# Adaptive layer norm block: first-batch preparation, modulation row transfers and value products regrouped

## What was changed

Three things. Batch 0: the modulation matmul is cut in 256 columns (shift and scale of the first norm) and the other 512, and the first norm uses the 256 at once, ahead of the rest of the modulation work; K and V of batch 0 go to PSUM banks of their own (`first_k, first_v = t_ps[0][:, 0, :], t_ps[1][:, 0, :]`) without waiting for the residual before them, and their second and third bf16 parts are made by VectorE instead of GpSimd. The modulation rows of DRAM are broadcast in two transfers, the nearer one (batches 0 and 1) issued behind the replicas of the first head group, the rest behind those of the other groups. The value products of all four key tiles are issued in step 3.

```diff
@@ -226,6 +226,7 @@
         late_ps = s_ps[1][:, 0, 0:NT * E].rearrange("p (t e) -> p t e", e=E)
         count_ps = s_ps[3][:, 0, 0:E]
         slot_sums = s_ps[2][:, 0, 0:2 * MAX_TILES].rearrange("p (s n) -> p s n", s=2)
+        first_k, first_v = t_ps[0][:, 0, :], t_ps[1][:, 0, :]
         x_ps, y_ps = s_ps[0][:, 0, 0:P], s_ps[1][:, 0, 0:D]
 
 
@@ -382,13 +385,14 @@
             sp.dma_start(gate_sb[:, :], gate).then_inc(s_weights_in, 16)
             sp.dma_start(x_all[:, SEQ:].rearrange("p (t d) -> p t d", d=D),
                          x_rows[SEQ:, :].rearrange("(t p) d -> p t d", p=P)).then_inc(s_x_rest_in, 16)
-            sp.wait_ge(s_const_dve, 15)
+            sp.wait_ge(s_mod_first, 2)
+            sp.wait_ge(s_const_dve, 13)
             sp.dma_start(mod_scr, mod[:, :]).then_inc(s_mod_stored, 16)
-            sp.wait_ge(s_mod_stored, 16)
             mod_line = mod_scr.rearrange("(o b) m -> o (b m)", o=1)
 
-            sp.dma_start(mod_rows[:, 2 * D:], mod_line[:, 2 * D:].broadcast_to([P, BATCH * MOD - 2 * D]))\
-                .then_inc(s_mod_rest_in, 16)
+            def mod_rest(c0, c1, done):
+
+                sp.dma_start(mod_rows[:, c0:c1], mod_line[:, c0:c1].broadcast_to([P, c1 - c0])).then_inc(done, 16)
 
             def keep(par, name, parts, scr, b):
 
@@ -424,6 +428,10 @@
                                           (slice(GH, HEADS), s_qk_rep_in["q"], s_qk_rep_in["k"])):
                 stack_q(0, 0, heads, q_done)
                 stack_k(0, 0, heads, k_done)
+                if heads.start == 0:
+                    sp.wait_ge(s_mod_stored, 16)
+                    mod_rest(2 * D, 2 * MOD, s_mod_near_in)
+            mod_rest(2 * MOD, BATCH * MOD, s_mod_rest_in)
 
             def batch(b, par, kind):
                 for g in range(GROUPS):
@@ -563,8 +571,6 @@
                 pool.tensor_tensor(part[2], max_rest[:, :], part[1], ALU.subtract).then_inc(s_max_split, 1)
 
             modulate("ln1", 0, h1[:, :, :], SA)
-            split("q", q_parts, q_rest, 0)
-            split("k", k_parts, k_rest, 0)
 
             def batch(b, par, kind):
                 for g in range(GROUPS):
@@ -573,6 +579,8 @@
                     if has(kind, g, 1):
                         split_max(n - 1, (g - 1) % 2)
                     if g == 0 and kind in (FIRST, MID):
+                        if isinstance(b, int) and b == 1:
+                            pool.wait_ge(s_mod_rest_in, 16)
                         modulate("ln1", b + 1, h1[:, :, :], SA)
                     if g == 1 and kind in (FIRST, MID):
                         split("q", q_parts, q_rest, b + 1)
@@ -584,7 +592,7 @@
                     if g == 3 and kind != FIRST:
                         modulate("ln2", b - 1, h2[:, :, :], SB)
 
-            pool.wait_ge(s_mod_rest_in, 16)
+            pool.wait_ge(s_mod_near_in, 16)
             pool.wait_ge(s_weights_in, 5 * 16)
             batches(pool, batch)
 
@@ -646,24 +654,24 @@
                 act.wait_ge(s_gate_mm, met(b - 2))
                 act.copy(h_t[:, :], misc).then_inc(s_ht_out, 1)
 
-            def high(name, parts, b):
+            def high(name, parts, b, src=misc):
                 act.wait_ge(s_qk_mm[name], b + 1)
                 act.wait_ge(s_qk_stored[name], met(b * PARTS * 16))
-                act.copy(parts[:, 0, :], misc).then_inc(s_qk_high[name], 1)
-
-            def v(b, par):
+                act.copy(parts[:, 0, :], src).then_inc(s_qk_high[name], 1)
+
+            def v(b, par, src=misc):
                 act.wait_ge(s_v_mm, b + 1)
                 if not (isinstance(b, int) and b < 2):
                     act.wait_ge(s_pv_mm, met((b - 1) * GROUPS))
                 act.copy(v_aug[par][:, :, :, 0:HD].rearrange("p t h d -> p (t h) d"),
-                         misc.rearrange("p (a d) -> p a d", d=HD)).then_inc(s_v_out, 1)
+                         src.rearrange("p (a d) -> p a d", d=HD)).then_inc(s_v_out, 1)
 
             act.wait_ge(s_first_mm, 1)
             act.copy(mod_rows[:, 0:2 * D], misc[:, 0:2 * D]).then_inc(s_first_out, 1)
             ht(0)
             high("q", q_parts, 0)
-            high("k", k_parts, 0)
-            v(0, 0)
+            high("k", k_parts, 0, first_k)
+            v(0, 0, first_v)
 
             def exp(n, slot, u):
                 heads, kt = T_UNITS[u]
@@ -820,36 +828,46 @@
                 ins.then_inc(s_ln_centred[ln], 1)
 
             dve.wait_ge(s_x_in, 16)
-            norm_stats("ln1", 0)
-
-
+            norm_halves("ln1", 0)
+            norm_sums("ln1", 0)
             dve.wait_ge(s_mod_mm, 1)
-            half = MOD // 2
-            dve.tensor_copy(mod[:, 0:half], s_ps[0][0:BATCH, 0, 0:half]).then_inc(s_const_dve, 1)
-            dve.tensor_copy(mod[:, half:MOD], s_ps[1][0:BATCH, 0, 0:half]).then_inc(s_const_dve, 1)
-            dve.wait_ge(s_const_dve, 6)
+            dve.tensor_copy(mod[:, SA], s_ps[0][0:BATCH, 0, SA]).then_inc(s_mod_first, 1)
+            dve.tensor_scalar(mod[:, CA], s_ps[0][0:BATCH, 0, CA], 1.0, None, ALU.add).then_inc(s_mod_first, 1)
+            norm_moments("ln1", 0)
+            norm_var("ln1", 0)
+
+
+            dve.wait_ge(s_first_out, 1)
+            centre("ln1", "ln2", 0, 0, CA)
+            dve.wait_ge(s_mod_mm, 2)
+            dve.tensor_copy(mod[:, 2 * D:MOD], s_ps[1][0:BATCH, 0, 0:MOD - 2 * D]).then_inc(s_const_dve, 1)
+            dve.wait_ge(s_const_dve, 5)
             for i, s in enumerate((GA, GB)):
                 dve.scalar_tensor_tensor(size_tmp[:, i, :], mod[:, s], -1.0, mod[:, s], ALU.mult, ALU.max)\
                     .then_inc(s_const_dve, 1)
                 dve.tensor_scalar(sign_tmp[:, i, :], mod[:, s], 0.0, 2.0, ALU.is_ge, ALU.mult)\
                     .then_inc(s_const_dve, 1)
-            for s in (CA, CB):
-                dve.tensor_scalar(mod[:, s], mod[:, s], 1.0, None, ALU.add).then_inc(s_const_dve, 1)
-            dve.wait_ge(s_const_dve, 12)
+            dve.tensor_scalar(mod[:, CB], mod[:, CB], 1.0, None, ALU.add).then_inc(s_const_dve, 1)
+            dve.wait_ge(s_const_dve, 10)
             dve.tensor_scalar(size_tmp[:, :, :], size_tmp[:, :, :], ADA_FLOOR, None, ALU.max)\
                 .then_inc(s_const_dve, 1)
-            dve.wait_ge(s_const_dve, 13)
+            dve.wait_ge(s_const_dve, 11)
             for i, s in enumerate((GA, GB)):
                 dve.scalar_tensor_tensor(mod[:, s], sign_tmp[:, i, :], 1.0, size_tmp[:, i, :], ALU.subtract, ALU.mult)\
                     .then_inc(s_const_dve, 1)
-            def resid(name, parts, rest, b):
+            def resid(name, parts, rest, b, src=misc):
 
                 dve.wait_ge(s_qk_high[name], b + 1)
                 dve.wait_ge(s_qk_split[name], met(b))
-                dve.tensor_tensor(rest[:, :], misc, parts[:, 0, :], ALU.subtract).then_inc(s_qk_resid[name], 1)
-
-            dve.wait_ge(s_first_out, 1)
-            centre("ln1", "ln2", 0, 0, CA)
+                dve.tensor_tensor(rest[:, :], src, parts[:, 0, :], ALU.subtract).then_inc(s_qk_resid[name], 1)
+
+            def first_split(name, parts, rest):
+
+                dve.wait_ge(s_qk_resid[name], 1)
+                dve.tensor_copy(parts[:, 1, :], rest[:, :]).then_inc(s_qk_split_chain[name], 1)
+                dve.wait_ge(s_qk_split_chain[name], 1)
+                dve.tensor_tensor(parts[:, 2, :], rest[:, :], parts[:, 1, :], ALU.subtract)\
+                    .then_inc(s_qk_split[name], 1)
 
 
             def ones(par):
@@ -857,7 +875,9 @@
 
             ones(0)
             resid("q", q_parts, q_rest, 0)
-            resid("k", k_parts, k_rest, 0)
+            first_split("q", q_parts, q_rest)
+            resid("k", k_parts, k_rest, 0, first_k)
+            first_split("k", k_parts, k_rest)
             ones(1)
 
 
@@ -948,8 +968,8 @@
                                 norm_moments("ln1", b + 1)
                                 norm_var("ln1", b + 1)
                             if u == 3:
-                                if kind == FIRST:
-                                    dve.wait_ge(s_mod_rest_in, 16)
+                                if isinstance(b, int) and b < 2:
+                                    dve.wait_ge((s_mod_near_in, s_mod_rest_in)[b], 16)
                                 centre("ln1", "ln2", b + 1, b - 1, CA)
                         if u == 4 and g == 1 and kind in (FIRST, MID):
                             resid("q", q_parts, q_rest, b + 1)
@@ -1103,13 +1123,14 @@
         @block.tensor
         def _(pe):
             pe.wait_ge(s_silu_done, 1)
-            half = MOD // 2
-            pe.matmul(s_ps[0][0:BATCH, 0, 0:half], silu_c[:, :], wmod_sb[:, 0:half], start=True, stop=True)
-            pe.matmul(s_ps[1][0:BATCH, 0, 0:half], silu_c[:, :], wmod_sb[:, half:MOD], start=True, stop=True)\
+            pe.matmul(s_ps[0][0:BATCH, 0, 0:2 * D], silu_c[:, :], wmod_sb[:, 0:2 * D], start=True, stop=True)\
                 .then_inc(s_mod_mm, 1)
 
-            pe.wait_ge(s_const_dve, 15)
```

(29 more changed lines are left out.)

## The program it belongs to

```python
x = L0_attn_x                                    # 8 batches of 512 tokens, 128 features; all f32
mod = (_silu(L0_c) @ L0_wmod).reshape(L0_c.shape[0], 6, 1, -1)
sa, ca, ga, sb, cb, gb = (mod[:, i] for i in range(6))      # shift, scale, gate of each half
ga = (2 * (ga >= 0) - 1) * jnp.maximum(jnp.abs(ga), 0.25)   # gb likewise
h = _layernorm(x, axis=-1) * (1 + ca) + sa
x = x + ga * _L0_attn_ref(h, Wq, Wk, Wv, Wo)     # causal attention, 16 heads of 8
h = _layernorm(x, axis=-1) * (1 + cb) + sb
x = x + gb * _L0_ffn_ref(h, gate_kernel, w0, w1, wo)        # top 2 of 8 experts, F = 512, gated by silu
return x
```

## The kernel as it stood

| what | value |
|---|---|
| median of three runs | 778.43 us (776.56 to 780.45) |
| profiled execution, its own time | 779.58 us |
| its span in the trace | 777.7 us |
| mean granted TensorE clock | 0.949 of full speed |
| busy: TensorE, VectorE, ScalarE, GpSimd | 640.5, 435.5, 352.3, 306.9 us |
| 0 to 50 us: TensorE, VectorE busy | 20.67, 25.80 us |
| 140 to 420 us: TensorE, VectorE, ScalarE busy | 267.27, 217.45, 176.42 us |
| 140 to 420 us: ScalarE's exponentials waiting for the shifted scores | 100.9 us |
| 140 to 420 us: VectorE's row maxima waiting for the scores | 44.7 us |

### Profiler output for the unedited kernel

How to read it: one execution, slowest core, us unless ns; L and a number is a source line. 1 busy time by engine, 2 the same in 40 slices (tenths; PEclk the granted TensorE clock), 3 DMA queues, 4 the chain that set the end, 5 groups by cost and what they waited for, 6 DMA issues and landing times.

```text
span 777.7 us, 16147 instructions
## 1 busy us (share of the span) xinstructions
PE 640.5 (82%) x4356; PEld 348.7 (45%) x4357; DVE 435.5 (56%) x1721; ACT 352.3 (45%) x820; POOL 306.9 (39%) x533
## 2 busy tenths in 40 slices
PE   3367999999989999999998169999998998979820
PEld 1123455455444454454444146555555555545510
DVE  5475879788767887878866633322222222222227
ACT  1024666666646665666664024333333333333332
POOL 4231233323333232332120115655556665555635
PEclk9998999999989999999999569999999999999965
DMA  7626043340503406042000640111111111101156
GB/s 258 155 68 142 5 104 77 76 106 24 144 19 77 103 23 144 16 108 73 3 16 2 217 131 30 33 34 34 34 34 31 34 34 34 34 27 34 34 152 186
DMA packets 38395, 56.10 MB, mean 72 GB/s; under 512 B 6984, under 2 KB 30536, under 8 KB 37056
## 3 DMA queue, kind: packets, MB, share of 16 engines
q1 hardware_dynamic: 33792, 46.05, 22.6%
q0 software_dynamic: 4544, 9.32, 4.0%
HBM read 39.79 MB, written 15.16 MB: 71 GB/s over the span
## 4 chain that ended last, share of the span: by engine, by line
PE 46%; issue 17%; POOL 16%; DMA 9%; DVE 6%; ACT 3%; POOLq 2%; SPq 0%; ACTq 0%; DVEq 0%
PE pv_ps L1181 11%; PE t_ps L1167 11%; PE s_ps L1153 8%; POOL work L603 7%; POOL y_scr L614 4%; DMA rep<-max_t 4%; DMA work<-h_scr,token_now 3%; PE t_ps L1169 3%; PE misc_ps L1123 2%; PE pv_ps L1229 2%; POOL token_now L600 2%; POOL pair_now L611 2%; DVE rep L1095 1%; PE misc_ps L1208 1%; PE misc_ps L1277 1%
## 5 line engine op out<-in xcount | busy, mean ns | idle before, releaser
L928 DVE CUSTOM_DVE_ANT_0 masked_s<-s_ps,mask_s 128x256 bf16<-128x256 f32 (+3 forms) x512 | 227.0, 487 | 79.3 <-PE s_ps L1153 73.9
L673 ACT ACTIVATE work<-t_ps 128x512 f32<-128x512 f32 (+2 forms) x384 | 197.6, 529 | 131.9 <-PE t_ps L1169 131.1
L1167 PE MATMUL t_ps<-rep 75*128 75x256 bf16 (+3 forms) x512 | 143.4, 306 | 17.5 <-DMA rep<-max_t 8.1
L1153 PE MATMUL s_ps<-rep 72*128 72x256 bf16 (+3 forms) x512 | 135.7, 311 | 13.1 <-issue 10.6
L1071 DVE COPY work<-misc_ps 128x256 f32<-128x256 f32 x71 | 30.1, 424 | 168.5 <-PE pv_ps L1335 168.5
L1169 PE MATMUL t_ps<-mask_t,ident_b 128*128 128x128 bf16 x512 | 103.4, 221 | 0.0
L1167 PEld LDWEIGHTS t_ps<-rep 75*128 75x128 bf16 x512 | 49.1, 98 | 104.6 <-ACT work L673 71.3
L1181 PE MATMUL pv_ps<-work,v_aug 128*9 128x512 f32 (+3 forms) x1024 | 94.5, 442 | 0.0
L614 POOL DMA_INDIRECT y_scr<-work,pair_now x71 | 70.7, 996 | 56.3 <-POOL pair_now L611 52.0
L603 POOL DMA_INDIRECT work<-h_scr,token_now x71 | 70.3, 991 | 53.5 <-POOL token_now L600 52.7
L1343 PE MATMUL s_ps<-rep,work 128*128 x568 | 81.1, 286 | 0.6 <-DVE work L1071 0.6
(11 more groups left out here) (176 smaller groups left out, 801.5 us busy)
## 6 DMA issues: line engine op xcount, KB each, us to landing
rep<-q_scr SPq DMA_DIRECT2D x21, 384.0 KB
rep<-k_scr SPq DMA_DIRECT2D x7, 1152.0 KB
rep<-in_L_ffn_w SPq DMA_DIRECT2D x2, 2048.0 KB, 11.7
rep<-y_scr SPq DMA_DIRECT2D x16, 256.0 KB, 5.3
q_scr<-split_area SPq DMA_DIRECT2D x24, 128.0 KB, 2.4
k_scr<-split_area SPq DMA_DIRECT2D x24, 128.0 KB, 8.2
mod_rows<-mod_scr SPq DMA_DIRECT2D x1, 2944.0 KB, 9.3
h_scr<-h SPq DMA_DIRECT2D x8, 256.0 KB, 2.4
```

Of the source, the lines that this page charges most:

```text
L673: act.activation(probs[:, slot, heads[0]:heads[-1] + 1, KT_AT[kt]:KT_AT[kt] + KT_W[kt]], t_ps[u % T_BANKS][:, 0, 0:len(heads) * KT_W[kt]] ...
L928: ins = dve.tensor_tensor_reduce(masked_s[:, u % S_BANKS, i * w:(i + 1) * w], s_ps[u % S_BANKS][:, 0, i * w:(i + 1) * w], mask_s[:, SEQ - ...
L1153: ins = pe.matmul(at, q_rep[par][0:PROD, hd, qt * P:(qt + 1) * P], k_rep[par][0:PROD, hd, 0:w], start=True, stop=True)
L1167: pe.matmul(at, k_rep[par][0:ROWS, hd, kt * P:(kt + 1) * P], q_rep[par][0:ROWS, hd, kt * P:SEQ], start=True, stop=True)
```

## A guess before measuring

TensorE was taken to set the pace through the attention loop, with ScalarE and VectorE waiting for it. From 778.4 us, 10 for the value products and 4 for the start gave 764.4, stated as 766 for partial absorption, range 758 to 774.

## Measured

Run time went down by 0.67%.

The changed kernel took 774.13 us (median; 767.64 to 788.67), the kernel before 778.51 us in the same comparison. The ratio is 0.9933 with a 95% interval of 0.9904 to 0.9962: about 5 us faster, where 12 were forecast. The median lies 0.13 us above the range of 758 to 774 us. In every comparison here the median is over all executions and the ratio leaves out the slow ones (788.67 us, and 785.77 us of the kernel before), so the ratio isn't the quotient of the two medians (0.9944).

What follows compares the result with a forecast made beforehand.

Steps and rivals of the forecast that it cites:

- What one burst saves: Attention loop, TensorE: one burst pays the value products' fixed part once instead of four times, 0.66 us less per head group.
- the forecast's own terms: Value products on TensorE: about 0.22 us for each set of four heads plus 0.22 us per 128 columns.
- What of that is net: Attention loop: 0.45 us net per head group, after ScalarE gives back an estimated 0.2 us.
- ScalarE's share: Steps ahead of the burst must follow ScalarE's 0.60 us exponentials with two score banks: an estimated 0.2 us given back.
- That 22 of the 32 groups keep it: Attention loop: 22 of 32 head groups counted as keeping the net 0.45 us, 10 us in all.
- The replica transfers: Attention loop: with VectorE's residual and norm work, they bind some of the 32 groups; 22 were counted for the saving.
- The start: Batch 0: last split about 6 us earlier; larger replicas behind 655 KB of modulation rows cost 2 us, so 4 remain.
- The strongest way to the other side: Loop: burst starves ScalarE and VectorE about 2.4 us; 0.4 us lost per group, kernel 787 us; slower given 0.07.

## Afterwards

### Why the prediction was wrong

The measured gain is 5 us (ratio 0.9933) where 12 were forecast, because the loop gave back the burst's saving. The main cause: TensorE's time was not what ended last in most of the groups. (A batch goes through attention in four groups of heads; the burst is the value products of a group issued in its step 3 alone, where they were spread over steps 1 to 4.) In the first and second group of a batch TensorE was held by a PSUM bank that VectorE freed late; between the third and the fourth it was held by the transfer of the row maxima, behind the replicas of Q and the stores of K; and a longer wait there is at times followed by a stretch at the half TensorE clock, worth several groups' savings. With both holds taken away, by moving two small VectorE operations one step ahead and by leaving out most of two of Q's three replicas, the kernel took 760.54 us with the burst and 774.44 us without: the burst is worth 13.9 us there. With both holds in place it was worth 4 to 5 us: 774.13 us against 777.72 with the new start alone, ratios to the kernel before of 0.9933 and 1.0001.

- **What one burst saves** was said to be 0.66 us of TensorE time per head group, the fixed part of three sets of value products. Right: the four sets took 2.34 us in one go, where the forecast's own terms give 3.06 spread and 2.40 in a burst.
- **What of that is net**, after ScalarE's share, was said to be 0.45 us. Right in size, but only where nothing else binds: 0.33 to 0.52 us per group once both holds were out, 0.32 us in the third groups of the changed kernel as it is.
- **That 22 of the 32 groups keep it** was the step that failed. The count rested on a view of the loop in which TensorE is busy almost all the time, not on what ends the wait in each group. It comes to 1.2 us a batch; the medians of the four groups' intervals together shrank by 0.7 us (45.56 to 44.90), and with both holds out the burst made them 1.9 us shorter (45.12 to 43.26). Measured from one transposition of the row maxima on TensorE (step 6 of each group) to the next, a first group of a batch went from 11.08 to 11.06 us, a second from 11.25 to 11.13. There this transposition needs the PSUM bank that VectorE empties after the row maxima of step 4. In the second groups the burst in step 3 puts those scores behind 2.34 us of value products; in the first groups that waited VectorE came to them late by itself, 0.5 us after they were there, straight from its norm work. With the two VectorE operations ahead of them, these intervals fell to 10.60 and 10.51 us.
- **The replica transfers** were named as something that binds "some" groups, without a size. In the third group three replicas of Q (384 KB each) and three stores of K (128 KB each), 1.5 MB in all, go out at the group's start and the 12 KB of maxima behind them; from the first issue to TensorE's release it was 11.3 us (330.04 to 341.32) in one group. A faster TensorE arrives there earlier and waits longer: 1.82 us against 0.92 in the same batch of the kernel before. With Q's replicas made light the intervals into the fourth group fell from a median of 12.44 us to 11.84, and the kernel to 767.20 us.
- **The clock** was not in the forecast at all. With the 1.82 us wait that ended at 341.32 the granted clock fell to 0.50 of 2.4 GHz, that is 1.2 GHz, and that group's interval was 18.0 us instead of 13.0: in this trace alone as much as the whole measured gain. With only the VectorE operations moved ahead, three intervals of 16.2 to 16.5 us in the trace took back what the first and second groups had won, and the time stayed at 774.25 us. Both are single traces of executions slower than their median (by 1.3 and 4 us), so what the half clock costs a typical execution isn't shown. That these operations gained nothing alone and 6.7 us once the replicas were light (767.20 to 760.54 us) is shown by the times.
- **The start** was said to leave 4 us. At its place that held as far as the traces can say: the second head group's scores began at 42.33 us, where two traces with the old start have 47.11 and 44.99. But with the new start alone the kernel took 777.72 us against 777.93 (ratio 1.0001, 0.9971 to 1.0032), so 4 us didn't reach the end in the typical execution. Its one trace, an execution quicker than the median, doesn't show where they went. That is open, and so is why start and burst together gave 0.9933 where each alone gave 1.0001 and 0.998 (0.9953 to 1.0008); the intervals are wide enough for much of that difference to be chance.
- **The strongest way to the other side**, that ScalarE and VectorE starve during the burst and can't make it up, didn't happen: ScalarE did wait for 1.7 to 2.8 us behind a burst, but no group became longer by it.

In the trace of the changed kernel the sum goes like this. The first transposition of the maxima is 4.8 us early, perhaps by chance in part (with the old start one trace had it at 52.65 us and another at 50.53). At the fourth it is 5.6 us, and over the 22 intervals that follow another 2.3 us are won (in spite of a longer stretch at the half clock at 213 us, 18.5 us against 16.9). The 18.0 us interval then loses 5.0, the last five win 1.9, and the rest of the kernel loses 0.6: 4.1 us in the span.

The Trainium skill, page "TensorE: Matmul & The Clock Gate", section "What's actually happening", says that TensorE's clock is gated between 1.2 and 2.4 GHz by how busy the engine has been, and that the hardware's sampling isn't tied to the kernel's own start. The traces agree with the two levels (PEclk 1.00 and 0.50), and with waits of like length having unlike outcomes: with the VectorE operations moved, 1.51 us at 298.09 was followed by the half clock and 1.86 us at 198.42 was not.

The Trainium skill, page "DMA: Bandwidth & Descriptors", section "Queues, rings and completion order", says that each DMA engine alternates between the queues it has work for, packet by packet. The maxima here are issued by the same engine as the replicas and stores that they follow; no run here put them on another queue, so what that would give isn't shown.

### What to carry to other kernels

Count a saving on the busiest engine only where its own work ends last: go through one period group by group and write down, for each wait of that engine, what ended it and with how much slack. When work is bunched, look at what other engines do in program order behind the step that gets delayed, above all the operations that free a shared buffer; moving two of them by one step shortened their groups by about half a microsecond each. And take a small transfer that an engine waits for as part of the block issued ahead of it, because a faster loop doesn't make that block shorter.

### What the runs showed of the hardware

The row of the granted clock can lack a stretch. It reads 1.00 for the kernel before up to 67 us, and 0.50 for the changed kernel from 24 to 61 us, so it looks as if the new start had brought the half clock. The durations say otherwise. First two rows of TensorE in the kernel before, then the same five microseconds of its clock and of the changed kernel's:

```profile
56.01 0.63 PE L1167 MATMUL t_ps<-rep 75*128 75x512 bf16 x1
...
56.87 0.38 PE L1167 MATMUL t_ps<-rep 75*128 75x512 bf16 x1
```

```profile
50.00:55.00 5.00, 3.99 (x11) 1.52 (x10) 3.90 (x15) 0.84 (x2) 2.19 (x2) 1.00 0.01 2
```

```profile
50.00:55.00 5.00, 5.00 (x19) 2.20 (x18) 3.96 (x18) 3.67 (x6) 2.07 (x3) 0.50 0.48 120
```

A matmul of 512 columns takes 0.38 us where the clock is 1.00 and 0.63 us where it is 0.50. In the kernel before it took 0.63 us up to 56.01, and the first five score matmuls took 2.19 us together, as in the changed kernel (2.18 us, granted 0.50). So both kernels ran their start at the half clock, the one to about 56.5 us and the other to 61, and the mean granted clocks of the traces (0.949 and 0.943 with the old start, 0.917 to 0.927 with the new one) can't be compared: the first two leave out that stretch. The timed executions bear this out: in the comparison with 29 of the kernel before, 8 have a mean of 0.914 to 0.927 and took 777.8 us (median), and the others, whose mean is 0.940 or more, 777.9. With the later end in the changed kernel the interval between its first two max transpositions is 9.45 us instead of 8.46; it then waited 0.93 us for the maxima at 63.67, where the kernel before waited 4.88 us at 69.60.

From 70 to 420 us the durations and the clock row agree in all eight traces. Up to 400 us four waits for the maxima, of 1.51 to 1.82 us, came with the half clock, and three of 1.60, 1.65 and 1.86 us did not.

Sets of four narrow f32 products (9 columns wide each, on four 32-row strips of the output) showed a fixed cost of about 0.22 us a set beside 0.22 us for every 128 moving columns, and one burst of four sets pays it once: 0.22 and ten times 0.22 are 2.4 us, and 2.34 were measured.
